# The last matrix product (adjacency times z) as Strassen's seven block products

## What was changed

The last product is split in 2 by 2 blocks: contraction blocks j and j + 8, output tiles i and i + 8, and columns 0 to 255 and 256 to 511. For each pair of output tiles seven products replace eight: 7 products x 8 blocks x 2 halves of z, each 256 columns wide. Five of the seven take a difference of two adjacency blocks as the stationary operand, which VectorE makes with one bitwise instruction each (`DIFF`); five take a sum or difference of blocks of z, each again split in a high and a low f16 half (`ZP`). The y stage's tiles are reordered so that tiles i and i + 8 follow each other (`TILE`). VectorE also rewrites every row tile of the adjacency once (`clean_adjacency`). The epilogue adds each product to the one or two output quarters it belongs to. The diff is cut to its core; left out are declarations of semaphores, the store loop and the same index change in three more loads.

```diff
@@ -74,6 +74,9 @@
     ZTILES = [h * NT + j for h in range(H) for j in ACTS[h]]
     NA = 4
     GT = 4
+    NP2 = NT // 2
+    TILE = [n // 2 + NP2 * (n % 2) for n in range(NT)]
+    ONE_F8 = 0x38383838
     AT_PREP, AT_HIGH, AT_LOW, AT_HID = 4, 10, 12, 13
     LOWS_AT = [0, 3, 4] + [5] * (H - 3)
     assert 3 * 4 * (DV + 1) <= 512
@@ -145,10 +147,17 @@
                 return S2P[:, t - NQ]
             return S2Q[:, t - NQ - NP] if t < 2 * NQ + NP else S2P[:, t - 2 * NQ - NP]
 
+        ZW = 7 * DD
+        ZP = [m.bitcast(f16).rearrange("p (x l d) -> p x l d", x=7, l=2)
+              for m in ([RZ[:, p * ZW:(p + 1) * ZW] for p in range(4)] + [RP[:, 2048 + p * ZW:2048 + (p + 1) * ZW] for p in range(2)]
+                        + [RQ[:, p * 2048:p * 2048 + ZW] for p in range(2)])]
+        YW = RG[:, 0:4 * D].rearrange("p (r u d) -> p r u d", r=2, u=2)
+        DIFF = [RG[:, 4 * D + r * 5 * 256:4 * D + (r + 1) * 5 * 256].bitcast(i32).rearrange("p (c j w) -> p c j w", c=5, j=NP2) for r in range(2)]
+        DIFF8 = [RG[:, 4 * D + r * 5 * 256:4 * D + (r + 1) * 5 * 256].bitcast(f8).rearrange("p (c j i) -> p c j i", c=5, j=NP2) for r in range(2)]
+
...
@@ -158,6 +167,8 @@
         ones = sb("ones", [P, P], bf16)
         TAB = sb("TAB", [P, 6, H, NT], f32)
         S1, S2, EE, FF, RHO, SK = (TAB[:, i] for i in range(6))
+        ZF = W5[:, 2:4, :]
+        ZC = TAB[:, 0:5].rearrange("p c h t -> p (c h t)").rearrange("p (c d) -> p c d", c=5)
         VC = sb("VC", [P, 3, H], f32)
         VM, C2, N2 = (VC[:, i, :] for i in range(3))
         RV = sb("RV", [P, H], f32)
...
             def load_panel(t):
-                gp.dma_start(panel(t), adj_p[t]).then_inc(panel_in[t], 16)
+                gp.dma_start(panel(t), adj_p[TILE[t]]).then_inc(panel_in[t], 16)
 
             def add_panel(t):
                 gp.wait_ge(panel_in[t], 16)
-                gp.dma_start(panel(t), adj_tp[t], accum_op=ALU.add).then_inc(panel_sum[t], 16)
+                gp.dma_start(panel(t), adj_tp[TILE[t]], accum_op=ALU.add).then_inc(panel_sum[t], 16)
...
@@ -765,7 +781,7 @@
                 if js[0] == 0:
                     pe.wait_ge(s2_done, t + 1)
                     if t >= 8:
-                        pe.wait_ge(yv_done, t - 7)
+                        pe.wait_ge(zf_done, t - 7)
                 for j in js:
                     for l in range(2):
                         last = mm(pb[(t + NQ) % 8][:, :], panel(t)[:, j, :], XH[:, l, j, :],
@@ -773,19 +789,33 @@
                 if js[-1] == NT - 1:
                     last.then_inc(y_ps, 1)
 
-            def o_product(t, js, cols=slice(0, D)):
-                if js[0] == 0 and t < 8:
-                    pe.wait_ge(yv_done, t + 9)
-                elif js[0] == 0:
-                    pe.wait_ge(ov_done, t - 7 + (cols.start > 0))
-                for j in js:
-                    if t == 0:
-                        pe.wait_ge(yv_done, j + 1)
-                    for l in range(2):
-                        last = mm(pb[(t + NQ + (cols.start > 0)) % 8][:, cols], MT8[:, j, t * P:(t + 1) * P], ZH[:, l, j, cols],
-                                  start=(j == 0 and l == 0), stop=(j == NT - 1 and l == 1))
-                if js[-1] == NT - 1:
-                    last.then_inc(o2_ps, 1)
+            def quarter(i, half_k, half_i):
+                return lambda j: MT8[:, j + NP2 * half_k, (i + NP2 * half_i) * P:(i + NP2 * half_i + 1) * P]
+
+            def o_bank(i, b):
+                return pb[4 * ((i + 1) % 2) + b]
+
+            def seven(i, js):
+                diff = lambda c: lambda j: DIFF8[i % 2][:, c, j, :]
+                products = ((0, 1, quarter(i, 0, 0), 3), (0, 0, quarter(i, 1, 1), 4), (2, 0, diff(0), 2), (2, 1, diff(2), 1),
+                            (1, 0, diff(1), 0), (1, 1, diff(3), 5), (3, 0, diff(4), 6))
+                for n, (b, half, left, x) in enumerate(products):
+                    if js[0] == 0 and n == 0:
+                        if i >= 2:
+                            pe.wait_ge(ov_done, i - 1)
+                        else:
+                            pe.wait_ge(zf_done, NT - 4 * (1 - i))
+                        pe.wait_ge(mt_clean, NT)
+                    if js[0] == 0 and n == 2:
+                        pe.wait_ge(diff_ready, i + 1)
+                    for j in js:
+                        if i == 0 and n == 0:
+                            pe.wait_ge(zl_done, j + 1)
+                        for l in range(2):
+                            last = mm(o_bank(i, b)[:, half * DD:(half + 1) * DD], left(j), ZP[j][:, x, l, :],
+                                      start=(j == 0 and l == 0 and n in (0, 2, 4, 6)), stop=(j == NP2 - 1 and l == 1), skip_group_check=True)
+                    if js[-1] == NP2 - 1 and n in (1, 3, 5, 6):
+                        last.then_inc(o2_ps, 1)
 
             y_product(NE, range(NT - LAG))
             for t in range(NT - LAG, NT):
@@ -794,14 +824,10 @@
             pe.wait_ge(v_added, NT)
             for t in range(NE + 1, NT):
                 y_product(t, range(NT))
-            for t in range(2):
-                o_product(t, range(NT - 1))
-            for t in range(2):
-                o_product(t, range(NT - 1, NT))
-            for t in range(2, NT - 1):
-                o_product(t, range(NT))
-            for e in range(2):
-                o_product(NT - 1, range(NT), slice(e * DD, (e + 1) * DD))
+            seven(0, range(NP2 - 1))
+            seven(0, range(NP2 - 1, NP2))
+            for i in range(1, NP2):
+                seven(i, range(NP2))
 
 
         @block.scalar
@@ -941,13 +967,24 @@
                 if t >= 3:
                     high_x(t - 3)
 
-            def high_z(t):
-                sc.wait_ge(y_ps, t + 1)
-                A(ZH[:, 0, t, :], pb[(t + NQ) % 8][:, :], ACT.Copy, scale=DSZ[:, t:t + 1]).then_inc(zh_done, 1)
+            def scaled_z(n):
+                sc.wait_ge(y_ps, n + 1)
+                A(ZF[:, n % 2, :], pb[(n + NQ) % 8][:, :], ACT.Copy, scale=DSZ[:, TILE[n]:TILE[n] + 1]).then_inc(zf_done, 1)
+
+            def high_z(p):
+                sc.wait_ge(zf_done, 2 * p + 2)
+                A(ZP[p][:, 0, 0, :], ZF[:, 0, 0:DD], ACT.Copy).then_inc(zh_done, 1)
+                A(ZP[p][:, 1, 0, :], ZF[:, 1, DD:D], ACT.Copy).then_inc(zh_done, 1)
+                sc.wait_ge(zc_done, 5 * p + 5)
+                A(ZP[p][:, 2:7, 0, :], ZC, ACT.Copy).then_inc(zh_done, 1)
 
             sc.wait_ge(xl_done, NT)
-            for t in range(NT):
-                high_z(t)
+            for p in range(NP2):
+                if p >= 1:
+                    sc.wait_ge(zl_done, p)
+                for u in range(2):
+                    scaled_z(2 * p + u)
+                high_z(p)
 
 
         @block.vector
@@ -1329,50 +1366,115 @@
                     own.wait(ve)
                     deviation(t, var_done)
 
-            def low_z(t):
-                ve.wait_ge(zh_done, t + 1)
-                V.scalar_tensor_tensor(ZH[:, 1, t, :], pb[(t + NQ) % 8][:, :], DSZ[:, t:t + 1], ZH[:, 0, t, :],
-                                       ALU.mult, ALU.subtract).then_inc(yv_done, 1)
-
-            for t in range(NT):
-                low_z(t)
-
-            def sum_tile(t):
-                u = t % 2
-                ve.wait_ge(o2_ps, t + 1)
-                if t >= 2:
-                    ve.wait_ge(out_st[u], (t // 2) * 16)
-                V.scalar_tensor_tensor(yw[:, u, :], pb[(t + NQ) % 8][:, :], -1.0 / ZS, X1[:, t, 0:D],
-                                       ALU.mult, ALU.add).then_inc(ov_done, 1)
-                ve.wait_ge(ov_done, t + 1)
-                stats(t, yw[:, u, :])
-                own.wait(ve)
-                deviation(t, var2_done)
-
-            def last_half(e):
-                t, u, cols = NT - 1, (NT - 1) % 2, slice(e * DD, (e + 1) * DD)
-                ve.wait_ge(o2_ps, t + 1 + e)
-                if e == 0:
-                    ve.wait_ge(out_st[u], (t // 2) * 16)
-                V.scalar_tensor_tensor(yw[:, u, cols], pb[(t + NQ + e) % 8][:, cols], -1.0 / ZS, X1[:, t, cols],
-                                       ALU.mult, ALU.add).then_inc(ov_done, 1)
-                ve.wait_ge(ov_done, t + 1 + e)
-                own.mark(V.bn_stats(bsth[:, e, :], yw[:, u, cols]))
-
-            def normalise(t):
-                u = t % 2
-                ve.wait_ge(rstd2_done, t + 1)
-                V.tensor_scalar(yw[:, u, :], yw[:, u, :], mv[:, u, 0:1], rstd[:, u:u + 1], ALU.subtract, ALU.mult).then_inc(out_ready, 1)
-
-            for t in range(NT - 1):
-                sum_tile(t)
-                if t == NT - 2:
-                    last_half(0)
-                normalise(t)
-            last_half(1)
-            own.wait(ve)
-            deviation(NT - 1, var2_done, bsth[:, :, :].rearrange("p e s -> p (e s)"))
-            normalise(NT - 1)
+            def clean_adjacency(t):
```

(129 more changed lines are left out.)

## What the kernel has to compute

```python
def _L0_gnn_ref(x, adj, W_seq, a1, a2, W_out, b_out):     # N = 2048, D_IN = 512, H = 16
    ...
    return jax.nn.elu(hidden)

def _L1_gnn_ref(x, Coefficient2, A):                      # called with Coefficient2 = A = adj
    def adjacent_mat(adj):
        adj = adj + jnp.eye(adj.shape[0], dtype=adj.dtype)
        deg = jnp.sum(adj, axis=1)
        dinv = jnp.where(deg > 0, deg ** (-0.5), 0.0).astype(adj.dtype)
        return dinv[:, None] * adj * dinv[None, :]
    adj = adjacent_mat((A + A.T) * 0.5)
    y = Coefficient2 @ adj
    y = y @ x
    return y

x = _layernorm(x + _L0_gnn_ref(x, adj, ...), axis=-1)
x = _layernorm(x + _L1_gnn_ref(x, adj, adj), axis=-1)
```

## Baseline

| what | value |
| --- | --- |
| time, median of 3 | 734.51 us (733.36 to 735.7) |
| profiled execution, its own time | 734.5 us |
| its span | 732.7 us |
| PE (TensorE matmul) busy | 715.0 us, 98% of the span |
| PE weight loads busy | 550.9 us, 75% |
| VectorE busy | 512.1 us, 70% |
| ScalarE busy | 425.0 us, 58% |
| GpSimd busy | 111.6 us, 15% |
| 640 to 680 us (last stage): PE / VectorE / ScalarE / GpSimd busy | 40.00 / 13.30 / 0.00 / 3.30 us |
| granted TensorE clock, mean over the run | 0.999 |

### Its profile

How to read it: one execution, slowest core, us unless ns; L and a number is a source line. 1 busy time by engine, 2 the same in 40 slices (tenths; PEclk the granted TensorE clock), 3 DMA queues, 4 the chain that set the end, 5 groups by cost and what they waited for, 6 DMA issues and landing times.

```text
span 732.7 us, 21423 instructions
## 1 busy us (share of the span) xinstructions
PE 715.0 (98%) x9707; PEld 550.9 (75%) x9707; DVE 512.1 (70%) x849; ACT 425.0 (58%) x328; POOL 111.6 (15%) x148
## 2 busy tenths in 40 slices
PE   7999999999999999999999999999999999999996
PEld 5878999999999999999999995444444444444444
DVE  4558999999999999999999956878721110332332
ACT  1568999999899999999999953333321010000000
POOL 0201010000211102113000011744322000000000
PEclk9999999999999999999999999999999999999999
DMA  9994424322433335333121223994069400101101
GB/s 331 417 394 160 147 58 134 89 51 58 86 67 77 70 57 89 67 81 60 35 57 46 60 61 65 185 192 91 15 108 169 68 1 1 43 30 44 43 30 43
DMA packets 33343, 71.11 MB, mean 97 GB/s; under 512 B 3044, under 2 KB 14052, under 8 KB 31076
## 3 DMA queue, kind: packets, MB, share of 16 engines
q1 hardware_dynamic: 24736, 51.64, 20.7%
q0 software_dynamic: 8240, 17.84, 16.7%
q10 hardware_dynamic: 276, 0.26, 0.1%
HBM read 77.86 MB, written 8.65 MB: 118 GB/s over the span
## 4 chain that ended last, share of the span: by engine, by line
PE 66%; ACT 14%; issue 7%; DVE 7%; DMA 4%; SPq 1%; POOL 1%; POOLq 0%; DVEq 0%; ACTq 0%
PE bank L661 18%; PE bank L785 14%; ACT RZ L868 12%; PE bank L771 11%; PE bank L662 10%; PE bank L733 8%; PE bank L741 4%; DVE RZ L1136 2%; DMA RZ<-in_L_gnn_W_seq_dram 2%; DMA RZ<-s_rows_dram 1%; ACT RP L846 1%; DVE RP L1048 1%; DVE RP L1071 1%; DVE RG L1150 1%; SPq L363 1%
## 5 line engine op out<-in xcount | busy, mean ns | idle before, releaser
L661 PE MATMUL bank<-RP,RG 128*128 128x132 f16 (+1 forms) x4096 | 366.4, 222 | 5.0 <-DVE RP L1071 3.1
L661 PEld LDWEIGHTS bank<-RP,RG 128*128 128x128 fp8e4 x4096 | 364.2, 98 | 6.7 <-DVE RP L1071 4.6
L662 PE MATMUL bank<-RP,MT 128*128 128x66 f16 (+1 forms) x4096 | 365.9, 194 | 0.0
L662 PEld LDWEIGHTS bank<-RP,MT 128*128 128x128 fp8e4 x4096 | 364.3, 98 | 0.2
L868 ACT ACTIVATE RZ<-RZ,TAB 128x2048 fp8e4<-128x2048 f32 x167 | 320.6, 1993 | 2.9 <-DMA RZ<-s_rows_dram 2.1
L1146 DVE TENSOR_TENSOR RG<-RZ,MT 128x512 int32<-128x512 int32 x167 | 114.0, 685 | 6.4 <-ACT RZ L868 5.2
L1136 DVE TENSOR_SCALAR RZ<-RZ,TAB 128x2048 int8<-128x2048 f32 x89 | 114.1, 1282 | 1.3 <-DMA RZ<-s_rows_dram 1.3
L785 PE MATMUL bank<-RZ,MT 128*128 128x512 f16 (+1 forms) x544 | 110.8, 366 | 0.0
L785 PEld LDWEIGHTS bank<-RZ,MT 128*128 128x128 fp8e4 x544 | 53.2, 98 | 57.6
L1334 DVE SCALAR_TENSOR_TENSOR RZ<-bank,DSZ,RZ 128x512 f16<-128x512 f32 x16 | 11.7, 749 | 73.2 <-ACT RZ L946 73.2
L1150 DVE TENSOR_TENSOR RG<-RZ,MT 128x512 int32<-128x512 int32 x89 | 61.9, 695 | 0.0
(11 more groups left out here) (126 smaller groups left out, 554.2 us busy)
## 6 DMA issues: line engine op xcount, KB each, us to landing
RG<-in_adj_t_dram SPq DMA_DIRECT2D x16, 1024.0 KB, 8.5
RZ<-s_rows_dram SPq DMA_DIRECT2D x60, 256.0 KB, 3.3
seq_copy_dram<-SEQ SPq DMA_DIRECT2D x8, 528.0 KB, 5.0
RZ<-in_x_dram SPq DMA_DIRECT2D x16, 256.0 KB, 3.7
RP<-in_adj_p_dram POOLq DMA_DIRECT2D x8, 512.0 KB, 8.1
RP<-in_adj_tp_dram POOLq DMA_DIRECT2D x8, 512.0 KB, 12.4
out_dram<-W SPq DMA_DIRECT2D x16, 256.0 KB, 2.0
RQ<-in_x_t_dram SPq DMA_DIRECT2D x2, 1024.0 KB, 13.7
```

What stands on the lines that cost most here:

```text
L661: mm(pb[b][:, c:c + 4 * d], step, both, start=(j == 0 and at == 0), stop=(j == NT - 1), skip_group_check=True)
L662: last = mm(pb[b][:, c:c + 4 * d].rearrange("p (e c d) -> p e c d", e=2, c=2)[:, :, 1, :], mask, edge, start=False, stop=(j == NT - 1), sk ...
```

## On the chip

The edit saved 1.5% of the run time.

| | before | after |
| --- | --- | --- |
| median of 4 launches | 733.95 us (733.36 to 735.7) | 723.35 us (721.95 to 2581.81) |
| median without the launch of 2581.81 us | | 722.31 us (721.95 to 724.39) |
| ratio after / before | | 0.9845, 95% interval 0.9814 to 0.9877 |
| profiled execution, its span | 732.7 us | 720.5 us |
| PE busy | 715.0 us, 9707 matmuls | 699.9 us, 10059 matmuls |

Of the four launches after the change three took 721.95, 722.31 and 724.39 us; the fourth took 2581.81 us. No trace of that launch was kept, its cause isn't known, and the ratio leaves it out. The median of all four lies halfway between 722.31 and 724.39 only because the long launch counts in it. The profiled launch is the one of 722.31 us.

What follows compares the result with a forecast made beforehand. The prediction took TensorE to set the pace where the change acts, with VectorE's added work beside the path. Its sum was 734.5 - 13.0 + 1.8 = 723.3 us; it predicted 723.5 us, range 721 to 728.

Steps and rivals of the forecast that it cites:

- Narrow matmuls keep the rate: Last stage on TensorE: a 256-column matmul with its own fp8 weights takes 109 ns, so 896 take 97.6 us.
- The longer end: Behind the last matmul: 4.4 us to the end of the last normalisation instead of 2.6, 1.8 us more.
- VectorE beside the path: Y and last stages: VectorE's work fits beside TensorE's, about 10.6 us against 13.8 and 10 against 12.2 a pair.
- the prediction's one figure for all pairs: VectorE's need per pair: about 10.6 us in the y stage, about 10 us in the last stage.
- TensorE's work that doesn't need them: Start of the last stage: TensorE has 3 us of work while the first differences wait for the y stage's end.
- The rival way to a slower kernel: Y stage: cleanings of some 4.3 us make VectorE the limit, about 108 us instead of 78, ending near 753; slower 0.07.
- -13.0: Last stage on TensorE: 97.6 us instead of 110.6, 13.0 us less, all on the path.
- +1.8 us: End behind the last matmul: 4.4 us instead of 2.6, so 1.8 us more.

## Looking back

### Why the prediction came true, and where its terms were off

**The main cause.** TensorE sets the end of this kernel from the y stage on, and the change takes one eighth of the last stage's columns from it at an unchanged rate per column. 480 matmuls of 512 columns at 216 ns and 64 of 256 at 109 ns became 896 of 256 columns at 109 ns, 110.6 us became 97.8 us, and no gap arose in either stage. With an eighth product added and all else of the change kept, the stage took 111.8 us and the kernel 737.29 us, slower than the 733.84 us of the kernel before on the same chip: the product left out is the whole gain. The page "TensorE: Matmul & The Clock Gate" of the Trainium skill gives, under Back-to-back issue gap, N / 2.4 + 2.5 ns at the full clock for what it calls the isolated gap. For 512, 256 and 192 columns that makes 215.8, 109.2 and 82.5 ns; the traces agree, with 215.9, 109.2 and 82.5, though these are streams with a load for each matmul. The same section states about 131 ns for a sustained stream of loads and matmuls of 512 columns; the trace shows 215.9 ns, and the measurement decides.

**Narrow matmuls keep the rate.** The prediction took 109 ns from the kernel before, whose last tile was already done 256 columns wide, and got 97.6 us for the stage; it was 97.82. A row for a weight load shows 98 ns, close enough to 109 to fear that loads set the pace. With 192 columns instead of 256 and as many loads, a matmul took 82.5 ns, so at 256 columns they do not. The seven products' stage is 0.2 us longer than forecast because a matmul took 109.2 ns and not 109.

**The longer end.** The prediction said 4.4 us from the last matmul to the last normalisation instead of 2.6, because VectorE must work off the sixth product before it comes to the seventh. Measured: 4.33 and 2.58 us. With 16 more matmuls (1.74 us) whose result nobody reads put ahead of the last product, that time fell to 2.68 us and the whole grew by 0.10 us only, so it is the sixth product's work that stands in the way.

**VectorE beside the path.** The prediction held that VectorE's added work fits beside TensorE's. It does, but the sizes were off, most of them to the safe side. A cleaning of 2048 fp8 elements was put at about 2.2 us and took 1.23 us. It is in place, fp8 to fp8, with one operand in SBUF, and needs no more than the 1.28 us of the int8 conversion of 2048 elements that the kernel has in the attention stage. Sums of z took 1.77 us, not 2. So a pair of the y stage with three cleanings needed 8.0 us from the second scaled tile on ScalarE (600.12 to 608.08) and not 10.6, and VectorE was busy 8.9 us of 12.2 in a later pair of the last stage, where about 10 had been set. Not every pair was so light: VectorE was busy 12.2 of the y stage's first 13.8 us and 11.2 of 12.2 us in the last stage's second pair, where it works off what was left over, and the prediction's one figure for all pairs passes over that. TensorE waited in none of them. With all cleanings and all differences done twice the kernel took 724.76 us, against 722 to 724.4 us; in the trace TensorE was held up once, by 0.90 us, at the first differences, which can't begin before the y stage ends. Done once they take 1.8 us, under the 3.06 us of TensorE's work that doesn't need them (the prediction said 3). The rival way to a slower kernel, a cleaning of 4.3 us that makes VectorE the y stage's limit, had a cleaning 3.5 times too dear.

**The sum.** -13.0 and +1.8 us were forecast, -12.76 and +1.75 came. The profiled span fell by 1.2 us more than that, very likely because the kernel's early part varies from launch to launch: with the same early code the y stage's long run started at 535.76 us in one launch and at 537.33 in another. 723.5 us was predicted. That the median of all four launches is 723.35 is luck, since the unexplained launch of 2581.81 us counts in it; without it the median is 722.31 us, 1.2 us below the forecast and still in its range of 721 to 728.

### What to carry to other kernels

Where TensorE sets the end at its full clock, price a change of its work in columns plus 2 to 3 ns for each matmul (here 215.9, 109.2 and 82.5 ns, where 512, 256 and 192 columns at 2.4 GHz are 213.3, 106.7 and 80.0), and look in the same kernel for a narrow matmul with its own weights to see that the rate holds. One level of block products is then worth one eighth of the stage less what its last epilogue adds, provided that the additions and differences fit beside it: here VectorE needs 9.6 of 12.2 us a pair, and with TensorE at 9.24 us a pair, by leaving a quarter of the columns out, the stage fell by 23.7 us but the span only by 16.6. Reckon the end apart from the stage: what a short last product leaves uncovered is the epilogue of the product before it, and it can eat a seventh of the gain (1.75 of 12.76 us).

### What the runs showed of the hardware

- A weight load whose row reads 98 ns went by every 82.5 ns in the stream of 192-column matmuls: the rows of loads overlap those of matmuls, and each other.
- VectorE rewrites 2048 fp8 elements in place in 1.23 us, 0.60 ns an element. The bitwise differences of 256 int32 elements (1024 fp8 entries) took 417 ns, as long as an f32 addition of 256 elements (419 ns).
- GpSimd's addition of 128 by 128 bf16 elements took 0.42 or 0.43 us in each of its six rows from 535 us on before, and up to 2.32 us after. In the timeline of the changed kernel it began beside VectorE's subtractions of two SBUF operands and ended just behind them:

```profile
547.31 0.41 DVE L1382 TENSOR_TENSOR RZ<-W,RZ 128x256 f16<-128x256 f32 x1
547.43 2.32 POOL L540 TENSOR_TENSOR RQ<-RQ,id 128x128 bf16<-128x128 bf16 x1 [2.98 <-DMA RQ<-in_adj_tp_dram]
547.65 0.41 DVE L1383 TENSOR_TENSOR RZ<-W,RZ 128x256 f16<-128x256 f32 x1
547.98 1.48 DVE L1384 TENSOR_TENSOR RZ<-TAB,RZ 128x1280 f16<-128x1280 f32 x1
```

VectorE's three instructions end at 549.46 us and GpSimd's at 549.75, and the same shows at 577.49 us (2.24 us). The page "SBUF — State Buffer" of the Trainium skill says, under Who interferes with whom, that a VectorE instruction with two SBUF inputs contends with a GpSimd instruction that reads SBUF; this trace agrees. Which of the two is held up differs: at 559.90 us GpSimd's addition took 0.54 us, and the five sums of z beside it took VectorE 2.00 us instead of 1.77. The delay cost nothing here, since the last panel was ready at 579.73 us and the 32 matmuls of its tile, 6.9 us, began only at about 607 (613.89 - 6.91).
